# A four-layer gated block on one core: six expert numbers per integer, tile scales in pieces, and another place for two loads

## The chip, the cores and the metric

The kernel runs on one core of a Trainium2 chip. The core has five engines that run side by side and wait for each other through semaphores: TensorE (PE in the rows), VectorE (DVE), ScalarE (ACT), GpSimd (POOL) and SyncE (SP), whose queue issues most of the transfers. Times are device microseconds (us) of that core; a number for a kernel is the median of its runs.

## The reference

The input `x` is 4 x 256 tokens of 256 numbers. Four sublayers each add `tanh(gate) * f(layernorm(x))` to it: cross-attention to 64 keys, a feed-forward layer with quantised rows and ternary weights, a second cross-attention with int8 rows, and a mixture of experts. The last one matters most here:

```python
router_logits = x @ gate_w.T
routing_probs = softmax(router_logits)
topk_w, topk_idx = top_k(routing_probs, 4)            # 4 of 16 experts for each token
topk_w = topk_w / topk_w.sum(-1, keepdims=True)
shared = silu_mul(x @ shared_gate_up.T, 704) @ shared_down.T
shared = shared * sigmoid(x @ shared_gate_vec.T)
def step(acc, ew):                                    # for each of the 16 experts
    w_gu, w_d, cw = ew
    h = silu_mul(x @ w_gu.T, 176)
    return acc + h @ w_d.T * cw[:, None]
return shared + sparse
```

## The kernel before

**Dense part.** The first three sublayers work on 8 tiles of 128 tokens, in 4 batches of 2. Their stages (`h_tr`, `q0`, `exp0`, `f_up`, `x1` and so on) are written down once, in the text `ORDER`. Each engine walks through that text and emits its own share of each stage, so a word that changes place moves instructions only on the engines that have work in that stage. `ehi:e` (ScalarE) and `elo:e` (VectorE) split the weights of expert `e` into a high and a low 16-bit part (L863, L1352); `weights1` prepares the second attention's weights (L902, L905 on ScalarE); `max_tr0:b` copies transposed maxima (L830) and `exp0:b` takes exponentials (L838); `f_tr:b` copies transposed feed-forward rows (L797), and `f_act:b` runs Silu and Gelu (L958, L961).

**Routing and the shared expert.** Each token goes to 4 experts. Its row is scattered (L744) into the tensor `xs` in HBM, grouped by expert and padded to tiles of 128 rows: `NT` = 47 tiles, numbered 0 to 46. Meanwhile the shared expert is computed in 12 steps (TensorE L1954 to L1970, ScalarE L1001, VectorE L1585 and L1593), and between them `tile_tables` works out which expert each tile belongs to. It packs four expert numbers of four bits into one integer, 12 integers in all (L1486 to L1489), and sets `tab_ready`.

**Tile stage.** TensorE reads all 12 integers into registers (`value_load`, L2061), then runs tiles 0 and 1 and the last shared product, then a loop. Iteration `i` of it does `gate_up(i+1)` (six matmuls, L2023 to L2025, from the weights of that tile's expert), `hidden_columns(i-1)` (three transposes, L2035 to L2037) and `tile_down(i-2)` (five matmuls, L2054 to L2058). `gate_up(i)` waits for `hl_done` of tile `i-2`. ScalarE takes Silu of the gate half (L1022), the high part of the product (L1029) and, as `evac_out`, the scaled output (L1037). VectorE multiplies gate and up (L1627), takes the low part (L1647) and copies the transposed rows (L1654). GpSimd scatters each output tile into the tensor `ys` in HBM (L781). There are four output buffers, so `evac_out(i)` waits until the scatter of tile `i-4` has landed.

**Input of the tiles.** SP loads the rows of two tiles at a time with a transposing DMA (L584) into four buffers; the transfer for tiles `j` and `j+1` waits until tile `j-7` has been through `gate_up`. The expert's numbers of each row (`meta`) come in two further loads, for tiles 0 to 7 and for the rest.

**Tile scales.** `combine(first, last)` makes, for a range of tiles, each row's weight (`cwt`, which `evac_out` multiplies by) and its target row (`tok`, which the scatter reads): two products (L1634, L1636), two sums (L1637, L1639) and three small steps (L1640 to L1642) on VectorE. It runs for tiles 0 to 7 in iteration 0 and for tiles 8 to 46 in iteration 4 of VectorE's loop. `base(half)` (L1619) adds the shared expert's output to `X` for half of the tokens.

**Slots.** Each token has four slots in `ys`. The slots of the first half of the tokens are complete once tile 30 is written, and SP loads them (2 x 1 MB, `parts[0]`, into the tile called PT) after the transposing load for tiles 40 and 41. VectorE adds them up (`add_parts`, L1659 to L1667, one instruction in each of four iterations for batch 0, four after the loop for batch 1). The second half's slots (4 x 512 KB into `early`) are loaded after the last tile has been written, and added by GpSimd (L786) and VectorE (L1696 to L1700); then the output goes out.

## Time and profile before

| what | us |
|---|---|
| median of 3 runs | 448.43 (447.34 to 449.55) |
| profiled execution, whole | 446.29 |
| its span, from the first to the last instruction | 444.5 |
| TensorE busy | 329.1 (74%) |
| VectorE busy | 311.8 (70%) |
| ScalarE busy | 214.3 (48%) |
| GpSimd busy | 175.7 (40%) |
| chain of waits: TensorE 43%, VectorE 30%, ScalarE 9%, issue 9%, DMA 5% | 444.5 |

The busy share is an average over stages with different limits, so it does not say what bounds any one of them. The chain of waits is the sequence of work that ended last, followed back from the last instruction; "issue" in it is time in which an engine waited for nothing that the profile shows. In the rows, a number in square brackets is idle time of the engine just before the instruction, with what ended it.

### The profile page before, as it was taken

The page shows a single profiled execution, that of the slowest core. Times are in us where ns is not written, and L with a number is a line of the kernel's source. Part 1 is how long each engine was busy: PE and PEld are TensorE (multiplying, and loading weights), DVE is VectorE, ACT ScalarE, POOL GpSimd, SP SyncE. Part 2 cuts the span into 40 slices and gives each one's busy share as a digit, 9 for nine tenths or more (in the row PEclk, how much of TensorE's full clock was granted, in tenths as well). Part 3 has the DMA queues.
Part 4 walks back from the last instruction along what each step waited for, and adds up shares of the span by engine and source line. Part 5 has one row for each costly group of instructions (what it writes and reads, how often), then busy time and mean ns, then how long its engine had stood idle before and what let it go on. Part 6 is the DMA issues. An engine that isn't in the chain of part 4 may idle for free.

```text
span 444.5 us, 7182 instructions
## 1 busy us (share of the span) xinstructions
PE 329.1 (74%) x2083; PEld 232.7 (52%) x2088; DVE 311.8 (70%) x811; ACT 214.3 (48%) x411; POOL 175.7 (40%) x270
## 2 busy tenths in 40 slices
PE   0759897775596564768889958999937799997810
PEld 0546685444384333646759835556515477775500
DVE  2789739959887989898874774888736655554534
ACT  1204435489964796653325424544513366665510
POOL 2550418610304432130402167887501355654532
PEclk9988689898588866887968856999969899999975
DMA  6995750377574000820900202356492367679353
GB/s 197 415 328 135 219 187 33 98 240 234 184 236 152 1 1 21 325 119 1 280 2 1 92 2 107 121 163 233 147 150 63 96 157 166 156 156 272 108 189 142
DMA packets 76453, 65.91 MB, mean 148 GB/s; under 512 B 49952, under 2 KB 68512, under 8 KB 75648
## 3 DMA queue, kind: packets, MB, share of 16 engines
q1 hardware_dynamic: 72624, 54.57, 43.0%
q0 software_dynamic: 3792, 10.88, 6.9%
q8 instruction: 19, 0.31, 0.3%
q14 instruction: 18, 0.15, 0.1%
HBM read 33.66 MB, written 27.18 MB: 137 GB/s over the span
## 4 chain that ended last, share of the span: by engine, by line
PE 43%; DVE 30%; ACT 9%; issue 9%; DMA 5%; POOL 2%; SPq 1%; DVEq 0%; ACTq 0%; POOLq 0%
PE ps L1751 4%; PE ps L1816 3%; PE ps L2023 3%; DVE mx L1201 3%; PE ps L2024 3%; PE ps L2025 3%; DMA early<-xs 2%; PE ps L1807 2%; PE ps L1737 2%; DVE early L1276 2%; DVE early L1280 2%; PE ps L1954 2%; DVE bst L1070 1%; PE ps L1956 1%; PE ps L1955 1%
## 5 line engine op out<-in xcount | busy, mean ns | idle before, releaser
L781 POOL DMA_INDIRECT ys<-qhl,mid x47 | 47.2, 1005 | 61.7 <-ACT qhl L1037 45.9
L1647 DVE TENSOR_TENSOR late<-hT,late 128x176 f16<-128x176 f32 x47 | 16.9, 359 | 34.8 <-ACT late L1029 34.8
L2023 PE MATMUL ps<-early 128*128 x94 | 30.7, 326 | 13.8 <-issue 7.1
L744 POOL DMA_INDIRECT xs<-early,mid x32 | 34.2, 1069 | 10.3 <-issue 9.5
L646 POOL TENSOR_SCALAR ve<-mv 128x2 f32<-128x2 f32 x16 | 4.8, 303 | 82.8 <-DVE mv L1073 82.6
L1037 ACT ACTIVATE qhl<-ps,wT 128x256 f32<-128x256 f32 x47 | 22.3, 474 | 21.7 <-PE ps L2058 19.8
L2024 PE MATMUL ps<-early 128*128 x94 | 30.3, 323 | 0.0
L2025 PE MATMUL ps<-early 128*128 x94 | 30.3, 322 | 0.0
L1201 DVE TENSOR_REDUCE mx<-ps 128x8 bf16<-128x512 f32 x32 | 20.4, 684 | 5.9 <-PE ps L1767 5.8
L1029 ACT ACTIVATE late<-hT 128x176 f16<-128x176 f32 x47 | 18.4, 393 | 10.3 <-DVE hT L1627 10.3
L1022 ACT ACTIVATE hT<-ps 128x176 f32<-128x176 f32 x47 | 14.8, 315 | 17.8 <-PE ps L2025 15.6
L1790 PE MATMUL ps<-qhl,early 128*128 128x256 f16 x64 | 20.2, 315 | 3.1 <-ACT PT L838 3.1
L2023 PEld LDWEIGHTS ps<-early 128*128 128x128 f16 x94 | 9.4, 100 | 23.1 <-issue 18.6
L1791 PE MATMUL ps<-qhl,early 128*128 128x256 f16 x64 | 19.9, 311 | 0.0
L1792 PE MATMUL ps<-qhl,early 128*128 128x256 f16 x64 | 19.7, 308 | 0.0
L1954 PE MATMUL ps<-xhl,late 128*128 128x512 f16 x48 | 18.8, 392 | 1.0 <-ACT xhl L797 0.6
L1793 PE MATMUL ps<-mT,negs 128*128 128x256 bf16 x64 | 19.5, 305 | 0.0
L1627 DVE SCALAR_TENSOR_TENSOR hT<-ps,hT 128x176 f32<-128x176 f32 x47 | 15.5, 330 | 5.7 <-ACT hT L1022 5.7
L797 ACT ACTIVATE hT<-ps 128x256 f32<-128x256 f32 x24 | 8.4, 380 | 22.8 <-PE ps L1716 22.6
L1001 ACT ACTIVATE qhl<-oo 128x512 f16<-128x512 f32 x12 | 7.6, 630 | 23.7 <-DVE oo L1585 23.7
L1654 DVE COPY late<-ps 128x384 f16<-128x384 f16 x47 | 16.6, 356 | 3.3 <-PE ps L2037 3.2
L1956 PE MATMUL ps<-xhl,late 128*128 128x512 f16 x48 | 18.7, 389 | 0.0
(313 smaller groups left out, 1087.3 us busy)
## 6 DMA issues: line engine op xcount, KB each, us to landing
early<-wx SPq DMA_DIRECT2D x10, 608.0 KB, 5.7
xs<-xhl SPq DMA_DIRECT2D x5, 1152.0 KB, 5.4
wx<-late SPq DMA_DIRECT2D x5, 608.0 KB, 3.3
wx<-xhl SPq DMA_DIRECT2D x5, 608.0 KB, 3.5
late<-experts SPq DMA_DIRECT2D x6, 384.0 KB, 4.4
early<-w SPq DMA_DIRECT2D x2, 1024.0 KB, 11.3
PT<-ys SPq DMA_DIRECT2D x2, 1024.0 KB, 6.8
early<-ys SPq DMA_DIRECT2D x4, 512.0 KB, 5.0
```

Source lines behind the costliest of these rows:

```text
L744: gp.indirect_dma_start(xs, bass.IndirectOffsetOnAxis(idx[:, t, k:k + 1], 0), XRi[:, t, :], None, bounds_check=XROWS - 1).then_inc(scat_do ...
L781: gp.indirect_dma_start(ys, bass.IndirectOffsetOnAxis(tok[:, i:i + 1], 0), oev[:, i % NOUT, :], None, bounds_check=TOP * B * S + NT * P - ...
L1037: nc.scalar.activation(oev[:, i % 4, :], ps[:, 6 + i % 2, 0:D], ACT.Copy, scale=cwt[:, i:i + 1]).then_inc(out_evac, 1)
L1201: v.tensor_reduce(mx[:, u, :].rearrange("p (i c k) -> p c i k", i=4, k=2)[:, c], ps[:, c, :].rearrange("p (i k m) -> p i k m", i=4, k=2), ...
L1790: mm(o, high, qh[:, b % 2, c, :], start=True, stop=False)
L1791: mm(o, high, ql[:, b % 2, c, :], start=False, stop=False)
L1792: mm(o, low, qh[:, b % 2, c, :], start=False, stop=False)
L1954: mm(ps[:, bank, :], wpart(wh, slot, k, j), xhl[:, 0, k, tok], start=k == 0, stop=False)
L1956: ins = mm(ps[:, bank, :], wpart(wl, slot, k, j), xhl[:, 0, k, tok], start=False, stop=k == KC - 1)
L2023: mm(o, x(0, k), w(0, k), start=k == 0, stop=False)
L2024: mm(o, x(1, k), w(0, k), start=False, stop=False)
L2025: ins = mm(o, x(0, k), w(1, k), start=False, stop=k == KC - 1)
```

## The change

There are four parts.

1. **Packing.** Six expert numbers go into one integer instead of four, so there are 8 integers instead of 12. VectorE makes them in 5 fused steps instead of 3. TensorE reads one before tile 0, and one at the start of each of the iterations 1 to 7.
2. **Tile scales in pieces.** `combine` becomes a generator over three ranges of tiles (0 to 7, 8 to 26, 27 to 46), with three pieces for each range; VectorE's loop runs one piece in each of the iterations -1 to 7. `evac_out` waits for the third range from tile 27 on. `base(1)` moves between the product and the low part of tile 1.
3. **Slots of the first half.** SP loads them behind all transposing loads. VectorE adds both batches up after its loop (8 instructions), and SP stores the second batch's output after it has issued the loads of the second half's slots.
4. **Early order.** Some words of `ORDER` change place.

```diff
-NQ = -(-NT // 4)
+PACK = 6
+NQ = -(-NT // PACK)
...
-            o_tr:0 exp0:1 h_rows:2 weights1 ehi:1 elo:1 pv0:1 o0:1 h_tr:2 go:0 x1:0 keys1 q0:2 o_tr:1 qb0:2 go:1
+            o_tr:0 exp0:1 h_rows:2 ehi:1 weights1 elo:1 pv0:1 o0:1 h_tr:2 go:0 x1:0 keys1 q0:2 o_tr:1 qb0:2 go:1
...
             for j in range(4, NT, 2):
                 transpose_rows(j)
-                if NTA + NXR <= j < NTA + NXR + 2:
-                    sp.wait_ge(cw_ready, 2)
-                    for i in range(NTA - NOUT, NTA):
-                        sp.wait_ge(*written(i))
-                    for b in range(2):
-                        load(parts[0][:, TPB * b:TPB * (b + 1)], yv[:, TPB * b:TPB * (b + 1)], ld_batch[b])
+            sp.wait_ge(cw_ready, 3)
+            for i in range(NTA - NOUT, NTA):
+                sp.wait_ge(*written(i))
             for b in range(2):
-                sp.wait_ge(fin_done, b + 1)
-                load(ov[:, b], yo[:, TPB * b:TPB * (b + 1), :], st_out)
+                load(parts[0][:, TPB * b:TPB * (b + 1)], yv[:, TPB * b:TPB * (b + 1)], ld_batch[b])
+            sp.wait_ge(fin_done, 1)
+            load(ov[:, 0], yo[:, 0:TPB, :], st_out)
             for i in range(NT - NOUT, NT):
                 sp.wait_ge(*written(i))
             sp.wait_ge(d_psum, NSH + NT)
             for t in range(T // 2):
                 load(parts[1][:, t], yv[:, T // 2 + t], part_load(t)[0])
+            sp.wait_ge(fin_done, 2)
+            load(ov[:, 1], yo[:, TPB:2 * TPB, :], st_out)
...
-                act.wait_ge(cw_ready, 1 if i < NXR else 2)
+                act.wait_ge(cw_ready, 1 if i < NXR else 2 if i < (NT + NXR) // 2 else 3)
...
-                step(v.scalar_tensor_tensor(quad, four[:, :, 3], float(E), four[:, :, 2], ALU.mult, ALU.add))
-                step(v.scalar_tensor_tensor(quad, quad, float(E), four[:, :, 1], ALU.mult, ALU.add))
-                v.scalar_tensor_tensor(quads, quad, float(E), four[:, :, 0], ALU.mult, ALU.add).then_inc(tab_ready, 1)
+                step(v.scalar_tensor_tensor(quad, packed[:, :, PACK - 1], float(E), packed[:, :, PACK - 2], ALU.mult, ALU.add))
+                for j in range(PACK - 3, 0, -1):
+                    step(v.scalar_tensor_tensor(quad, quad, float(E), packed[:, :, j], ALU.mult, ALU.add))
+                v.scalar_tensor_tensor(quads, quad, float(E), packed[:, :, 0], ALU.mult, ALU.add).then_inc(tab_ready, 1)
...
-            def combine(first, last):
+            def combine(groups):
+                for first, last in groups:
+                    i = slice(first, last)
+                    dve.wait_ge(ld_raw[first > 0], 16 * (NS // 2 + 1))
+                    done(v.tensor_tensor(ge[:, i, 0:E], meta[:, i, E:2 * E], oh[:, i, :], ALU.mult))
+                    yield
+                    a = done(v.tensor_tensor(oh[:, i, :], meta[:, i, 0:E], oh[:, i, :], ALU.mult))
+                    dve.wait_ge(pre, a)
+                    b = done(v.tensor_reduce(etf[:, i], ge[:, i, 0:E], axis=AX.X, op=ALU.add))
+                    yield
+                    v.tensor_reduce(cwt[:, i], oh[:, i, :], axis=AX.X, op=ALU.add)
+                    dve.wait_ge(pre, b)
+                    step(v.scalar_tensor_tensor(padded[:, i], etf[:, i], 0.0, own[:, i], ALU.is_equal, ALU.mult))
+                    step(v.scalar_tensor_tensor(etf[:, i], etf[:, i], -1.0, padded[:, i], ALU.add, ALU.add))
+                    v.tensor_copy(tok[:, i], etf[:, i]).then_inc(cw_ready, 1)
+                    yield
...
+            tile_scales = combine(((0, NXR), (NXR, (NT + NXR) // 2), ((NT + NXR) // 2, NT)))
             base(0)
             for i in range(-1, NT + 1):
-                if i == 0:
-                    base(1)
                 if 0 <= i - 1:
                     evac_hidden(i - 1)
                 if 0 <= i + 1 < NT:
                     tile_product(i + 1)
+                    if i == 0:
+                        base(1)
                     tile_low(i + 1)
-                if i == 0:
-                    combine(0, NXR)
-                elif i == 4:
-                    combine(NXR, NT)
-                elif i == NT - 5:
-                    dve.wait_ge(base_done, T)
-                    dve.wait_ge(ld_batch[0], 32)
-                    sums = add_parts(0, TPB, parts[0][:, 0:TPB])
-                if NT - 5 <= i < NT - 1:
-                    next(sums)
+                if i < 8:
+                    next(tile_scales)
...
-            four_experts = [pe.value_load(quads[0:1, q:q + 1], min_val=0, max_val=E ** 4 - 1) for q in range(NQ)]
+            numbers = []
+            def load_numbers():
+                q = len(numbers)
+                numbers.append(pe.value_load(quads[0:1, q:q + 1], min_val=0, max_val=E ** PACK - 1))
...
+            load_numbers()
             pe.wait_ge(we_ready, 16 * (sum(tails) + 1 + NE))
             pe.wait_ge(h32_done, NSH - 1)
...
             for i in range(1, NT + 2):
+                if i < NQ:
+                    load_numbers()
                 if i + 1 < NT:
                     gate_up(i + 1, expert(i + 1))
```

What stands in a row on the engines at the places that the prediction speaks of follows. Line numbers differ by a few between the two kernels, as the change adds lines.

TensorE from the last TENSOR_LOAD (one `value_load` from `wT`, the tile that holds the integers) to the first matmuls of tile 0, in the kernel before. Eleven more such pairs stand directly ahead.

```order
935 L2061 TENSOR_LOAD wT
936 L2061 ISA x2
937 L2023 REGISTER_ALU [waits ld_xs0,h32_done,we_ready]
938 L2023 ISA
939 L2023 MATMUL ps<-early 128x352
940 L2024 MATMUL ps<-early 128x352
```

The same place in the changed kernel, and the start of iteration 2 of the loop (`gate_up(3)`), where a load stands ahead of the wait for `hl_done`.

```order
913 L2062 TENSOR_LOAD wT [waits tab_ready]
914 L2062 ISA x2
915 L2019 REGISTER_ALU [waits ld_xs0,h32_done,we_ready]
916 L2019 ISA
917 L2019 MATMUL ps<-early 128x352
...
965 L2033 MATMUL ps<-idh,late 128x128
966 L2062 TENSOR_LOAD wT
967 L2062 ISA x2
968 L2019 REGISTER_ALU [waits hl_done]
```

Eleven loads have left the place ahead of tile 0, and seven stand singly in the iterations 1 to 7.

VectorE around the tile scales of tiles 8 to 46, in the kernel before (iteration 4 of its loop): all seven instructions stand between the low part of tile 5 and the copy that iteration 5 begins with.

```order
534 L1647 TENSOR_TENSOR late<-hT,late 128x176 [waits hh_done]
535 L1634 TENSOR_TENSOR PT<-PT,wT 128x39x16 [waits ld_raw1]
536 L1636 TENSOR_TENSOR wT<-PT,wT 128x624 [waits pre]
537 L1637 TENSOR_REDUCE wT<-PT 128x39
538 L1639 TENSOR_REDUCE wT<-wT 128x39 [waits pre]
539 L1640 SCALAR_TENSOR_TENSOR wT<-wT 128x39
540 L1641 SCALAR_TENSOR_TENSOR wT<-wT 128x39 [waits qsmall]
541 L1642 CAST mid<-wT 128x39 [waits qsmall]
542 L1654 COPY late<-ps 128x384 [waits d_psum,ht_psum]
```

The changed kernel, iterations 2 to 4 of the same loop, with the three pieces for tiles 8 to 26.

```order
529 L1637 TENSOR_TENSOR PT<-PT,wT 128x19x16 [waits ld_raw1]
530 L1660 COPY late<-ps 128x384 [waits ht_psum]
...
533 L1639 TENSOR_TENSOR wT<-PT,wT 128x304
534 L1641 TENSOR_REDUCE wT<-PT 128x19 [waits pre]
535 L1660 COPY late<-ps 128x384 [waits d_psum,ht_psum]
...
538 L1643 TENSOR_REDUCE wT<-wT 128x19
539 L1645 SCALAR_TENSOR_TENSOR wT<-wT 128x19 [waits pre]
540 L1646 SCALAR_TENSOR_TENSOR wT<-wT 128x19 [waits qsmall]
541 L1647 CAST mid<-wT 128x19 [waits qsmall]
```

One run of seven has become three runs of one, two and four instructions, on half the tiles, and the same again for tiles 27 to 46.

SP's queue at the end, in the kernel before and then in the changed kernel. PT receives the first half's slots, `early` the second half's.

```order
141 L584 DMA_TRANSPOSE early<-xs 128x4x256 x19
142 L473 DMA PT<-ys 128x2048 x2
143 L584 DMA_TRANSPOSE early<-xs 128x4x256 x2
144 L584 DMA_TRANSPOSE early<-xs 128x4x128
145 L473 DMA out<-oo 128x2x256 x2
146 L473 DMA early<-ys 128x1024 x4
```

```order
141 L585 DMA_TRANSPOSE early<-xs 128x4x256 x21
142 L585 DMA_TRANSPOSE early<-xs 128x4x128
143 L474 DMA PT<-ys 128x2048 x2
144 L474 DMA out<-oo 128x2x256
145 L474 DMA early<-ys 128x1024 x4
146 L474 DMA out<-oo 128x2x256
```

The two slot loads have moved behind the last three transposing loads, and one store behind the four later slot loads.

## Rows read from the trace of the kernel before

**Rows 1.** Busy time, granted clock and DMA share of four stretches.
```profile
core 0: us, PE busy (x) PEld busy (x) DVE busy (x) ACT busy (x) POOL busy (x), PEclk, DMA share, GB/s
322.90:330.00 7.10, 0.01 (x1) 0.02 (x2) 3.05 (x7) 0.63 (x1) 0.00 (x0) 0.73 1.38 126
330.00:333.00 3.00, 3.00 (x11) 1.58 (x12) 0.34 (x1) 0.62 (x2) 0.00 (x0) 0.50 1.34 176
...
350.30:353.40 3.10, 3.04 (x14) 1.95 (x15) 1.28 (x5) 0.86 (x3) 1.05 (x1) 0.50 0.12 42
353.40:399.50 46.10, 46.10 (x392) 32.83 (x391) 25.07 (x83) 30.22 (x84) 26.25 (x27) 1.00 0.66 150
```

**Rows 2.** TensorE's register loads on line 2061: ns min/median/max, first and last start.
```profile
L2061 PEldq TENSOR_LOAD <-wT x12: 294/300/493, 321.5 to 329.0; - x12
```

**Rows 3.** TensorE by time: start, length; tiles 0, 40, 41, 42, 46.
```profile
322.59 0.27 PE L1970 MATMUL ps<-late,qhl 128*128 128x256 f16 x1
329.99 0.47 PE L2023 MATMUL ps<-early 128*128 x1 [7.13 <-issue]
...
404.75 0.31 PE L2023 MATMUL ps<-early 128*128 x1
...
408.01 0.32 PE L2023 MATMUL ps<-early 128*128 x1 [1.48 <-DVE late L1647]
...
411.93 0.32 PE L2023 MATMUL ps<-early 128*128 x1 [2.14 <-DMA early<-xs]
...
418.78 0.32 PE L2023 MATMUL ps<-early 128*128 x1
```

**Rows 4.** SP's queue in order of time, 318 to 332 us: start, length.
```profile
321.51 0.57 SPq L473 DMA_DIRECT2D PT<-xs  x1
...
323.83 0.58 SPq L473 DMA_DIRECT2D PT<-xs  x1
324.46 7.52 SPq L584 DMA_TRANSPOSE early<-xs  x2
```

**Rows 5.** DMA issues from 315 to 345 us: KB, us to landing.
```profile
PT<-xs SPq DMA_DIRECT2D x1, 624.0 KB, 8.2
PT<-xs SPq DMA_DIRECT2D x1, 128.0 KB, 3.6
```

**Rows 6.** VectorE in order of time: base(0), products of tiles 3, 9, 39, combine.
```profile
325.00 1.65 DVE L1619 SCALAR_TENSOR_TENSOR X<-ps,sg,X 128x256 f32<-128x256 f32 x4
...
340.49 0.33 DVE L1627 SCALAR_TENSOR_TENSOR hT<-ps,hT 128x176 f32<-128x176 f32 x1
341.28 0.36 DVE L1647 TENSOR_TENSOR late<-hT,late 128x176 f16<-128x176 f32 x1 [0.47 <-ACT late L1029]
...
345.04 0.80 DVE L1634 TENSOR_TENSOR PT<-PT,wT 128x624 f32<-128x624 f32 x1
...
355.01 0.33 DVE L1627 SCALAR_TENSOR_TENSOR hT<-ps,hT 128x176 f32<-128x176 f32 x1
...
404.68 0.33 DVE L1627 SCALAR_TENSOR_TENSOR hT<-ps,hT 128x176 f32<-128x176 f32 x1
```

**Rows 7.** The chain of waits from 400 us on: start, length, what.
```profile
400.36 11.04 DMA early<-xs
...
420.27 0.68 DVE PT L1664
...
426.60 2.45 DMA ys<-qhl,mid
...
429.18 3.71 DMA early<-ys
```

**Rows 8.** DMA issues from 399 to 413 us: KB, us to landing.
```profile
PT<-ys SPq DMA_DIRECT2D x2, 1024.0 KB, 6.8
```

**Rows 9.** VectorE in order of time: a packing step, and an early expert's low part.
```profile
313.25 0.18 DVE L1488 SCALAR_TENSOR_TENSOR wT<-wT 128x12 f32<-128x12 f32 x1
...
57.76 1.43 DVE L1352 SCALAR_TENSOR_TENSOR xhl<-late,xhl 128x1216 f16<-128x1216 f32 x1 [4.64 <-ACT xhl L863]
```

More of the change, by code:

```diff
@@ L247, in flamingo_kernel @@
         etf = wTl[:, 752:752 + NT]
-        four = wTl[:, 752:752 + 4 * NQ].rearrange("p (q j) -> p q j", j=4)
+        packed = wTl[:, 752:752 + PACK * NQ].rearrange("p (q j) -> p q j", j=PACK)
         quad = wTl[:, 800:800 + NQ]
@@ L353, in flamingo_kernel @@
             ternary max_tr0:0 q0:1 qb0:1 exp0:0 ehi:0 max0:1 pv0:0 h_stats:2 h_stats:3 max_tr0:1 elo:0 o0:0
-            o_tr:0 exp0:1 h_rows:2 weights1 ehi:1 elo:1 pv0:1 o0:1 h_tr:2 go:0 x1:0 keys1 q0:2 o_tr:1 qb0:2 go:1
-            h_rows:3 h_tr:3 f_rows:0 ehi:2 x1:1 values1 ehi:3 f_tr:0 elo:2 f_up:0 f_act:0 max0:2 f_rows:1 q0:3
-            max_tr0:2 elo:3 qb0:3 f_tr:1 exp0:2 max0:3 f_stats:0 f_up:1 ehi:4 ehi:5 f_act:1 elo:4 f_norm:0
-            max_tr0:3 ehi:6 pv0:2 f_stats:1 f2_rows:0 o0:2 o_tr:2 exp0:3 elo:5 f2_int:0 f2_tr:0 pv0:3 f_norm:1
+            o_tr:0 exp0:1 h_rows:2 ehi:1 weights1 elo:1 pv0:1 o0:1 h_tr:2 go:0 x1:0 keys1 q0:2 o_tr:1 qb0:2 go:1
+            h_rows:3 h_tr:3 f_rows:0 ehi:2 x1:1 values1 ehi:3 f_tr:0 elo:2 f_up:0 f_act:0 max0:2 max_tr0:2
+            f_rows:1 q0:3 elo:3 qb0:3 exp0:2 f_tr:1 max0:3 f_stats:0 f_up:1 ehi:4 f_act:1 elo:4 f_norm:0 ehi:5
+            ehi:6 pv0:2 f_stats:1 max_tr0:3 f2_rows:0 o0:2 o_tr:2 exp0:3 elo:5 f2_int:0 f2_tr:0 pv0:3 f_norm:1
             ehi:7 elo:6 o0:3 go:2 f2_rows:1 elo:7 x1:2 f2_int:1 ehi:8 o_tr:3 elo:8 f_rows:2 go:3 f_tr:2 x1:3
-            f_up:2 down:0 ehi:9 f_rows:3 f_act:2 x2:0 f2_tr:1 x_rows:0 f_tr:3 f_up:3 f_stats:2 f_act:3 down:1
-            f_norm:2 x2:1 x_tr:0 q1:0 x_rows:1 f_stats:3 x_tr:1 elo:9 qb1:0 max1:0 max_tr1:0 f2_rows:2 f2_int:2
+            f_up:2 down:0 f_rows:3 ehi:9 f_act:2 x2:0 f2_tr:1 x_rows:0 f_tr:3 f_up:3 f_stats:2 f_act:3 down:1
+            f_norm:2 x2:1 x_tr:0 q1:0 x_rows:1 f_stats:3 x_tr:1 qb1:0 elo:9 max1:0 max_tr1:0 f2_rows:2 f2_int:2
             q1:1 qb1:1 exp1:0 f2_tr:2 down:2 f_norm:3 x2:2 f2_rows:3 x_rows:2 pv1:0 max1:1 x_tr:2 o1:0 max_tr1:1
@@ L1628, in tile_product @@
                                        ALU.mult, ALU.mult).then_inc(h32_done, 1)
-            def combine(first, last):
-                i = slice(first, last)
-                dve.wait_ge(ld_raw[first > 0], 16 * (NS // 2 + 1))
-                a = done(v.tensor_tensor(ge[:, i, 0:E], meta[:, i, E:2 * E], oh[:, i, :], ALU.mult))
-                dve.wait_ge(pre, a)
-                a = done(v.tensor_tensor(oh[:, i, :], meta[:, i, 0:E], oh[:, i, :], ALU.mult))
-                b = done(v.tensor_reduce(etf[:, i], ge[:, i, 0:E], axis=AX.X, op=ALU.add))
-                dve.wait_ge(pre, b)
-                v.tensor_reduce(cwt[:, i], oh[:, i, :], axis=AX.X, op=ALU.add)
-                step(v.scalar_tensor_tensor(padded[:, i], etf[:, i], 0.0, own[:, i], ALU.is_equal, ALU.mult))
-                step(v.scalar_tensor_tensor(etf[:, i], etf[:, i], -1.0, padded[:, i], ALU.add, ALU.add))
-                v.tensor_copy(tok[:, i], etf[:, i]).then_inc(cw_ready, 1)
+            def combine(groups):
[14 more added lines that the diff above has]
+                    yield
             def tile_low(i):
@@ L1677, in _ @@
                     tile_product(i + 1)
+                    if i == 0:
+                        base(1)
                     tile_low(i + 1)
-                if i == 0:
-                    combine(0, NXR)
-                elif i == 4:
-                    combine(NXR, NT)
-                elif i == NT - 5:
-                    dve.wait_ge(base_done, T)
-                    dve.wait_ge(ld_batch[0], 32)
-                    sums = add_parts(0, TPB, parts[0][:, 0:TPB])
-                if NT - 5 <= i < NT - 1:
-                    next(sums)
-            dve.wait_ge(ld_batch[1], 32)
-            for _ in add_parts(TPB, TPB, parts[0][:, TPB:2 * TPB]):
-                pass
+                if i < 8:
+                    next(tile_scales)
+            dve.wait_ge(base_done, T)
+            for b in range(2):
+                dve.wait_ge(ld_batch[b], 32)
+                add_parts(TPB * b, TPB, parts[0][:, TPB * b:TPB * (b + 1)])
             for t in range(T // 2):
@@ L2060, in _ @@
             pe.wait_ge(tab_ready, 1)
[L2061 removed]
+            numbers = []
+            def load_numbers():
+                q = len(numbers)
+                numbers.append(pe.value_load(quads[0:1, q:q + 1], min_val=0, max_val=E ** PACK - 1))
             def expert(i):
[L2064 removed]
+                return (numbers[i // PACK] >> (4 * (i % PACK))) & (E - 1)
+            load_numbers()
             pe.wait_ge(we_ready, 16 * (sum(tails) + 1 + NE))
```

7 lines of the change are left out of this document (1 added, 6 removed).

## The prediction

> **What bounds the kernel.** I read the busy time by stretch first, then the chain of waits, then the instructions in order of time at the two ends of the tile stage. From 353.4 to 399.5 us TensorE is busy for the whole 46.1 us at the full clock, 2.4 GHz [rows 1]. The products of tiles 9 and 39 start at 355.01 and 404.68 [rows 6], so a tile costs 49.67 / 30 = 1.66 us there, and nothing can be gained but TensorE work. Around that stretch TensorE waits in four places:
>
> - Ahead of tile 0: the last shared matmul starts at 322.59 and lasts 0.27, and tile 0 starts at 329.99, after 7.13 us idle that no other engine ended [rows 3]. TensorE's sequencer is reading 12 numbers there, the first from 321.5, the last from 329.0 [rows 2]: 7.5 / 11 = 0.68 us each.
> - After it: the clock stands at 0.50 (1.2 GHz) from 330.0 to 333.0, following that idle time, and again from 350.3 to 353.4, following the tile scales [rows 1].
> - Tile scales: products of tiles 3 and 9 are 14.52 us apart, not 6 x 1.66 = 9.96 [rows 6].
> - End: tiles 40 to 46 take 14.03 us, not 9.96. Tile 41 comes 3.26 us after tile 40 and tile 42 another 3.92 later, the latter after a wait for its transposing load [rows 3]. That wait heads the chain there, with 11.04 us from its issue at 400.36 [rows 7]; the 2 MB of slot loads, issued just ahead, take 6.8 us each [rows 8].
>
> The sum is made against the profiled execution: span 444.5, whole 446.3, which is 2.1 under the median of 448.43.
>
> **Packing.** Five fused steps for three: two more of 0.18 [rows 9] with their gaps, +0.4 us, in VectorE's row of shared-expert work with nothing beside them (0 to 0.5).
>
> With one load ahead of tile 0, the sequencer is free at about 321.5 + 0.7 = 322.2, before the last matmul ends at 322.9. What is late next is the first transposing load. It stands directly ahead of the small `meta` load, which is issued at 321.51 [rows 4] and lands 3.6 later [rows 5], so it lands between 321.5 and 325.1. I take 323.5, so tile 0 comes about 6.4 us sooner. VectorE then limits. `base(0)` ends at 326.65 [rows 6] as before; product to low part is 0.8 [rows 6]; the product of tile 1 falls at about 328.1, `base(1)` (1.65 again) ends at 329.8, the low part at 330.4, two small pieces and tile 2 follow, and the product of tile 3 comes at about 333.6 against 340.49: **-6.9**. The third transposing load agrees with that. It is issued at 324.46, behind the large `meta` load, which lands at 323.83 + 8.2 = 332.0 [rows 4, 5]; tile 4 can start at about 333.3. Had the first one landed at 325.1, 5 would be left; with no wait at all, 7.1.
>
> The seven loads in the loop take 7 x 0.68 = 4.8 us of the sequencer. The first of the twelve starts at 321.5 while TensorE works on until 322.9 [rows 2, 3], so a load runs beside matmuls that are already queued, and in iterations 1 to 7 TensorE waits for VectorE anyway. I take **+0.5** (0 to 4.8). `gate_up` and all behind it on TensorE are queued behind each load, and ScalarE's Silu waits for them.
>
> **Tile scales.** An undisturbed turn of VectorE's loop, product to product with its wait for ScalarE, is about 1.33 us (0.8 from product to low part [rows 6], two instructions more). A piece adds to it. Half of the 0.80 us for 624 numbers [rows 6] is about 0.42 per large operation; the pieces are 0.42, 0.95 and 1.0, their turns 1.75, 2.3 and 2.3. Two ranges make 12.7 us where 14.52 stood: **-1.8**. The bounds are 0 (the clock falls again and eats it) and 14.52 - 9.96 = 4.6 (all pieces hidden). `evac_out` of tile 27 needs the third range, made in iteration 7, long before. `base(1)` is in the sum above.
>
> **Slots.** The last three transposing loads no longer queue behind 2 MB. Tile 42's interval was 3.92; 1.66 of it is its own and some 0.3 comes from late outputs, which leaves 2.0. The 1.6 us ahead of tile 41 is something else: `evac_out` waits until the scatter four tiles back has landed, and the scatters share the DMA engines with the slot loads. It only comes later, around tile 44, since the loads are issued once tile 39 has been through `gate_up`. So **-2.3**, with the 0.3 by which a sum on VectorE lengthened the turn of tile 46 (bounds 0 and 4.1, the whole excess).
>
> The sums leave the loop. Of those, 0.68 at 420.27 and one like it two instructions later stand in the chain [rows 7]: **-1.4** (0 to -2). They now come as 8 x 0.69 = 5.5 us after the loop. Their cover is the last scatter's landing (2.45) and the first slot load of the second half (3.71) [rows 7], behind a scatter that itself starts 3 us after VectorE's last copy: 9 us. If that cover were gone, 5.5 us would be added. SP's store of batch 0 now comes just after the last tile and that of batch 1 behind the four slot loads, where nothing waits for it but the end.
>
> **Early order.** `ehi:1` moves ahead of `weights1` on ScalarE. VectorE's low part of expert 1, at 57.76, had waited 4.64 us for it [rows 9] and normalises the second batch after it; it can start 1.6 sooner, of which TensorE's own work leaves 0.9. The swaps of `max_tr0`, `exp0`, `f_tr` and `ehi:5` trade places on a ScalarE that is nearly full there. I take **-0.5** for all of it. No row has those orders; one wait of this kind costs 1 to 2 us, so I bound it at -2.5 and +2.
>
> Sum: 0.4 - 6.9 + 0.5 - 1.8 - 2.3 - 1.4 - 0.5 = -12.0. The profile would show 434.3, the median 448.4 - 12.0 = **436.4 us**.
>
> **Two rules of the Trainium skill speak against this.** Low clock follows the idle time [rows 1]. By the Trainium skill, TensorE: Matmul & The Clock Gate, section HAM oscillation, a loop of short bursts with waits between them keeps falling to the low clock; by that rule, the trace agreeing so far, iterations 1 to 7 would run at 1.2 GHz, as in rival C. The slot loads and scatters slow each other [rows 3, 8]. By DMA: Bandwidth & Descriptors of the Trainium skill, section Issuing engines are not separate DMA queues, transfers from SP and GpSimd interleave on the same engines, so moving a load moves the contention and does not end it; that is rival B.
>
> **Rivals.**
>
> A, the start is handed on. The transposing loads land late when TensorE no longer gives them 7 us, and VectorE's pieces fill the rest. For it: DMA share 1.38 from 322.9 to 330.0 [rows 1]. Against: their issue does not depend on TensorE. The start gives 4 instead of 6.9, the scales 0: 436.4 + 4.7 = 441.
>
> B, contention at the end. The loads fall on the last seven tiles, whose scatters are on the way to the end; the end gives nothing (2.3 + 1.4 lost): 440.1.
>
> C, slower. Each load in the loop waits until TensorE is empty, so that all 4.8 us show (+4.3), and the clock falls for tiles 1 to 7. TensorE starts 11 matmuls in 3.0 us at 0.50 and 392 in 46.1 us at the full clock [rows 1], so a tile's 1.66 us about double, 7 tiles 11.6. 436.4 + 15.9 = 452.3. It is slower than before once these two cost over 12.0. Against it: the first load ran beside matmuls [rows 2, 3].
>
> D, the early order costs its upper bound and more, 3 us, as ScalarE's exponentials now stand ahead of the feed-forward copies: 440.
>
> **Chances.** Forecast 0.55, A 0.16, B 0.14, D 0.08, C 0.04; 0.03 for more gain than forecast, to the bounds (430). The range 430.5 to 443 leaves out C and combinations of A, B and D. A measurement can tell about 0.5% from no change, so 446.2 to 450.7 is "same". Faster 0.94, same 0.03, slower 0.03.
>
> **What would show it.** Eight TENSOR_LOADs, one ahead of tile 0; TensorE idle under 1.5 us ahead of tile 0 instead of 7.13; products of tiles 3 and 9 about 12.7 apart; no wait for a transposing load near tile 42, but one of about 1.5 us behind `evac_out` near tile 44; VectorE's eight sums done before the second half's slots land. Wrong would be: TensorE idle in iterations 1 to 7 with no engine ending it (C), tile 0 waiting for a DMA beyond 325 (A), or tiles 40 to 46 still taking 14 us (B).

## The result and the profile after

The changed kernel takes 430.03 us (429.39 to 432.63, 4 runs) where the kernel before, beside it, takes 448.57 us. The ratio is 0.960 (95% interval 0.955 to 0.965). A second comparison on another chip gave 429.95 against 445.99 us and a ratio of 0.964 (0.960 to 0.969), so the gain is 16 to 18.5 us by the medians. The forecast was 436.4 us, a gain of 12.0, with a range of 430.5 to 443. The direction was right, the gain was a third to a half larger than forecast, and the time lies 0.5 us below the low end of the range.

The profiled execution takes 429.39 us, its span 427.6 us. That is 16.9 us less than the profiled execution before. First the tile stage's beginning: busy time, granted clock (PEclk) and DMA share by stretch, in the trace of the changed kernel.

```profile
core 0: us, PE busy (x) PEld busy (x) DVE busy (x) ACT busy (x) POOL busy (x), PEclk, DMA share, GB/s
318.90:324.00 5.10, 3.30 (x24) 2.19 (x24) 3.94 (x11) 1.51 (x4) 0.00 (x0) 1.00 1.20 175
324.00:330.00 6.00, 3.77 (x29) 2.42 (x30) 4.96 (x19) 2.27 (x6) 0.17 (x1) 1.00 0.77 128
...
339.00:342.00 3.00, 2.60 (x22) 1.72 (x21) 2.46 (x10) 1.50 (x4) 1.26 (x3) 1.00 0.52 124
...
345.00:386.00 41.00, 41.00 (x350) 29.09 (x348) 22.58 (x75) 27.02 (x75) 23.35 (x25) 1.00 0.68 158
```

Both stretches at 0.50 of [rows 1] are gone: the clock stays at 1.00 (2.4 GHz) although TensorE is busy for only 3.77 of 6.00 us from 324 to 330. From 345 to 386 us it has no idle time, as in the busy stretch before.

TensorE in order of time at tiles 0, 2, 3 and 4 (start, length, then idle time before and what ended it):

```profile
319.36 0.32 PE L2019 MATMUL ps<-early 128*128 x1 [0.52 <-DMA early<-xs]
...
324.02 0.32 PE L2019 MATMUL ps<-early 128*128 x1 [1.36 <-DVE late L1653]
...
326.29 0.32 PE L2019 MATMUL ps<-early 128*128 x1 [1.04 <-DVE late L1653]
...
329.24 0.32 PE L2019 MATMUL ps<-early 128*128 x1 [1.17 <-DMA early<-xs]
```

The group of its register loads (ns min/median/max, first and last start):

```profile
L2062 PEldq TENSOR_LOAD <-wT x8: 298/305/498, 317.4 to 336.1; - x8
```

The idle 7.13 us ahead of tile 0 [rows 3] are 0.52 us now, ended by the first transposing load. After that TensorE waits for VectorE and once, at tile 4, for the third transposing load. The eight loads begin at 317.4, under the last shared matmuls.

VectorE in order of time: the products of tiles 0, 3, 9, 39 and 46, and the first and the last of the eight sums.

```profile
322.53 0.33 DVE L1629 SCALAR_TENSOR_TENSOR hT<-ps,hT 128x176 f32<-128x176 f32 x1
...
328.64 0.33 DVE L1629 SCALAR_TENSOR_TENSOR hT<-ps,hT 128x176 f32<-128x176 f32 x1
...
341.74 0.33 DVE L1629 SCALAR_TENSOR_TENSOR hT<-ps,hT 128x176 f32<-128x176 f32 x1
...
391.10 0.33 DVE L1629 SCALAR_TENSOR_TENSOR hT<-ps,hT 128x176 f32<-128x176 f32 x1
...
403.81 0.33 DVE L1629 SCALAR_TENSOR_TENSOR hT<-ps,hT 128x176 f32<-128x176 f32 x1
...
405.94 0.68 DVE L1665 TENSOR_TENSOR X<-X,PT 128x512 f32<-128x512 f32 x1
...
410.65 0.69 DVE L1670 TENSOR_TENSOR oo<-X,PT 128x512 f32<-128x512 f32 x1
```

These answer to [rows 6]. The sums end at 411.34, well ahead of the second half's first slot load at 416.17. The end, first SP's queue (start, length):

```profile
392.02 1.64 SPq L474 DMA_DIRECT2D PT<-ys  x2
```

These two loads in the list of DMA issues (KB, us to landing):

```profile
PT<-ys SPq DMA_DIRECT2D x2, 1024.0 KB, 8.4
```

ScalarE's `evac_out` with its wait, in order of time:

```profile
399.16 0.47 ACT L1038 ACTIVATE qhl<-ps,wT 128x256 f32<-128x256 f32 x1 [1.50 <-DMA ys<-qhl,mid]
```

The chain of waits (start, length, what):

```profile
392.63 6.43 DMA ys<-qhl,mid
...
409.83 2.41 DMA ys<-qhl,mid
...
412.39 3.76 DMA early<-ys
```

TensorE no longer waits for a transposing load here; the chain goes through a scatter that takes 6.43 us beside the 2 MB of slot loads. The 1.50 us for which `evac_out` waits on it are the forecast's stall of about 1.5 us; the product of tile 44 comes late by it, and TensorE waits ahead of tile 45:

```profile
400.65 0.32 PE L2019 MATMUL ps<-early 128*128 x1 [1.02 <-DVE late L1653]
```

### The profile page after: what moved, and what is told of

It is laid out like the page before. It is cut to its first block, busy times and chain, and to the rows that moved or that the text cites. A ratio compares the mean times of both kernels' runs of the same rounds, so it can differ in the third digit from the quotient of the medians.

```text
span 427.6 us, 7183 instructions
## 1 busy us (share of the span) xinstructions
PE 323.8 (76%) x2083; PEld 230.0 (54%) x2088; DVE 312.0 (73%) x820; ACT 214.6 (50%) x411; POOL 172.5 (40%) x270
## 4 chain that ended last, share of the span: by engine, by line
DVE 27%; PE 19%; issue 18%; POOL 15%; ACT 10%; DMA 7%; SPq 2%; POOLq 0%; ACTq 0%; DVEq 0%
POOL ys L782 6%; POOL xs L745 5%; PE ps L1803 3%; DVE mx L1202 3%; PE ps L1747 3%; DMA early<-xs 2%; DMA ys<-qhl,mid 2%; PE ps L1812 2%; ACT mid L849 2%; DVE bst L1071 2%; DMA early<-proj 1%; SPq L474 1%; ACT early L959 1%; PE ps L1712 1%; DVE early L1277 1%
## 5 line engine op out<-in xcount | busy, mean ns | idle before, releaser
L1653 DVE TENSOR_TENSOR late<-hT,late 128x176 f16<-128x176 f32 x47 | 16.9, 360 | 32.5 <-ACT late L1030 32.5
L2019 PE MATMUL ps<-early 128*128 x94 | 29.6, 315 | 6.8 <-DVE late L1653 4.2
L1038 ACT ACTIVATE qhl<-ps,wT 128x256 f32<-128x256 f32 x47 | 22.3, 474 | 21.1 <-PE ps L2054 17.0
L2021 PE MATMUL ps<-early 128*128 x94 | 29.4, 312 | 0.0
L2020 PE MATMUL ps<-early 128*128 x94 | 29.3, 312 | 0.0
L1786 PE MATMUL ps<-qhl,early 128*128 128x256 f16 x64 | 19.6, 306 | 3.2 <-ACT PT L839 3.1
L1030 ACT ACTIVATE late<-hT 128x176 f16<-128x176 f32 x47 | 18.5, 393 | 6.7 <-DVE hT L1629 6.4
L1950 PE MATMUL ps<-xhl,late 128*128 128x512 f16 x48 | 18.7, 390 | 1.4 <-issue 0.8
L1787 PE MATMUL ps<-qhl,early 128*128 128x256 f16 x64 | 19.3, 302 | 0.0
L1788 PE MATMUL ps<-qhl,early 128*128 128x256 f16 x64 | 19.3, 302 | 0.0
L1951 PE MATMUL ps<-xhl,late 128*128 128x512 f16 x48 | 18.7, 389 | 0.0
L1952 PE MATMUL ps<-xhl,late 128*128 128x512 f16 x48 | 18.7, 389 | 0.0
L1803 PE MATMUL ps<-V,PT 128*128 128x34 f32 x128 | 17.8, 305 | 1.0 <-DVE X L1311 1.0
L1747 PE MATMUL ps<-hT,wT 128*128 128x256 f32 x32 | 14.5, 632 | 5.2 <-ACT hT L798 4.7
```

The lines of the kernel that those rows point to most:

```text
L1038: nc.scalar.activation(oev[:, i % 4, :], ps[:, 6 + i % 2, 0:D], ACT.Copy, scale=cwt[:, i:i + 1]).then_inc(out_evac, 1)
L1747: ins = mm(ps[:, bank, c * S:(c + 1) * S], w[:, k, c * P:(c + 1) * P], hT[:, k, b * S:(b + 1) * S], start=k == 0, stop=k == KC - 1)
L1786: mm(o, high, qh[:, b % 2, c, :], start=True, stop=False)
L1787: mm(o, high, ql[:, b % 2, c, :], start=False, stop=False)
L1788: mm(o, low, qh[:, b % 2, c, :], start=False, stop=False)
L1803: ins = mm(ps[:, bank, VW * j:VW * (j + 1)], PT[:, b % 2, i, c, u * P:(u + 1) * P], V[layer][:, b, j, :], start=True, stop=True)
```

## One table for all executions

Ahead of the tile stage single executions differ by chance as well as by the change. So each trace is cut at the same instructions: VectorE's first low part of the queries (q), its last product of the shared experts (h), the products of tiles 3, 9, 39 and 46 (p3 to p46), and the end. Figures are us between two marks; go is VectorE's first `X` of stage go, counted from q. Stage is h to p46. Order names the list of the early stages.

```
run                          order  q      q-go   q-h     h-p3   p3-9   9-39   39-46  p46-end  stage
before                       old    19.61  46.60  303.40  17.48  14.52  49.67  16.46  23.33    98.13
before_new_order             new    20.80  44.59  300.66  17.52  14.54  49.65  15.13  23.38    96.84
before_ehi1_only             ehi:1  20.66  44.22  300.36  17.51  14.52  49.68  16.45  23.31    98.16
before_other_swaps           others 19.82  46.52  300.38  17.70  14.63  49.62  16.86  23.35    98.81
after                        new    19.64  43.23  299.33   9.67  13.10  49.36  12.71  23.76    84.84
after_again                  new    19.42  43.26  296.46   9.67  12.46  49.36  12.83  24.28    84.32
after_old_order              old    21.88  46.35  303.37   9.66  12.39  49.38  13.32  23.77    84.75
after_reads_ahead            new    19.70  43.35  299.48  14.89  12.33  49.34  13.00  24.06    89.56
after_scales_at_once         new    20.95  44.39  300.72   9.66  15.37  49.65  13.56  23.81    88.24
after_slots_midway           new    20.43  43.34  299.45   9.67  12.68  49.37  18.86  23.76    90.58
after_slots_old_place        new    20.53  44.44  300.77   9.66  12.39  49.35  15.85  23.80    87.25
after_slots_apart            new    22.29  43.61  299.76   9.67  12.45  49.36  12.98  23.75    84.46
after_pieces_inside          new    20.95  43.97  300.18   8.40  11.90  49.69  13.48  23.75    83.47
after_inside_reads_spread    new    20.76  43.26  299.39   8.30  11.32  50.82  13.55  24.26    83.99
```

Read down a column: what no edit touches repeats to 0.2 us in h-p3, to 0.1 in 9-39, to 0.7 in p3-9, to some 1.7 in 39-46, and varies by 3 us in q and 4 in q-h. The variation of q is chance, that of q-h in good part. VectorE's first query row in two executions, the changed kernel and the changed kernel with the old order, ahead of anything that any edit moves:

```profile
19.42 0.75 DVE L1534 SCALAR_TENSOR_TENSOR qhl<-ps,qhl 128x256 f16<-128x256 f32 x2 [1.08 <-ACT qhl L819]
```

```profile
21.88 0.76 DVE L1534 SCALAR_TENSOR_TENSOR qhl<-ps,qhl 128x256 f16<-128x256 f32 x2 [1.90 <-ACT qhl L819]
```

The same kernel twice, the first profiled execution of the changed kernel and the second (`after_again`), differs in q-h too: the second reached h 3.1 us sooner. The difference arises in one place. Between go and h (q-h less q-go) twelve of the fourteen executions take 256.1 to 257.0 us; `after_again` takes 253.2 and `before_other_swaps` 253.9. From 236 to 250 us the granted clock was 0.76 in each of the twelve, 0.88 in `after_again` and 0.95 in `before_other_swaps`. TensorE was busy for at least 13.87 of these 14 us in all of them, so in the twelve the slow matmuls did not come right behind idle time. An example is a run of 32 narrow matmuls on line 1803 in the first execution of the changed kernel, at an earlier place and then at this one, 8 us after the last wait that its trace shows on TensorE (at 226.0 us):

```profile
188.35 3.73 PE L1803 MATMUL ps<-V,PT 128*128 128x34 f32 x32 [0.97 <-DVE X L1311]
...
234.31 5.04 PE L1803 MATMUL ps<-V,PT 128*128 128x34 f32 x32
```

What decides between the two clocks there stays open; no edit goes with it. A whole time therefore prices a term of 1 to 2 us badly; the columns behind h do it well.

## Experiments

**The early order.** Ahead of h the two profiles stand 4.02 us apart, where the forecast had 0.1. Theory S: the list did that. Rival: it did 0.5 and the rest is chance or comes from elsewhere. Three kernels are the one before with only its list changed: all of it, one swap, and the rest.

```diff
-            o_tr:0 exp0:1 h_rows:2 weights1 ehi:1 elo:1
+            o_tr:0 exp0:1 h_rows:2 ehi:1 weights1 elo:1
```

> The kernel before with nothing changed but the list of the early stages, which is the changed kernel's. Theory S (the list alone gave what the two traces show ahead of the tile stage, VectorE's start of the shared experts' last part 4.0 us earlier): 4.2 us faster than before, ratio 0.991; VectorE's low part of expert 1 starts near 55.5 instead of 57.76 and f_act's Relu of ScalarE near 81.7 instead of 85.7. Theory P (the prediction's size was right, and the other 3.7 us come from elsewhere in the changed kernel or from the clock of one profiled execution): 0.5 us faster, ratio 0.999.

Measured: 443.6 against 446.7 us, ratio 0.9967 (0.9935 to 1.0000). The two medians alone would give 0.993: the ratio is not their quotient, and here the two differ by 1.6 us.

> The kernel before with one swap: ehi:1 stands ahead of weights1, all else in the old order. Theory S1 (this swap carries most of it, since TensorE's go:0 matmuls come 1.7 us sooner and then no longer run at 1.2 GHz, 3.5 us instead of 5.2): 3.3 us faster, ratio 0.9925, and a granted clock of about 1.0 from 58 to 64 us. Theory P1 (the prediction's 0.9): ratio 0.998. Theory R (the other swaps carry it): ratio 1.000.

Measured: 443.84 us, ratio 0.9943 (0.9913 to 0.9973).

> The kernel before with the new list, except that ehi:1 stays behind weights1. Theory S1: 0.7 us faster (0.5 to 1), ratio 0.998, since only what the traces show after 64 us is left. Theory R (these swaps carry it): 3 to 4 us faster, ratio 0.992. Rival D of the prediction (they cost time because exponentials stand ahead of feed-forward copies): up to 3 us slower, ratio 1.005.

Measured: 447.51 us, ratio 1.0026 (0.9998 to 1.0054).

So the one swap carries the gain, as theory S1 has it, and the other swaps together gain nothing in time. The size in time is 1.5 us for the whole list and 2.5 for the swap by the ratios, 3.1 and 2.9 by the medians, all under the 4.2 and 3.3 that I expected from the two profiles. The table's q-h by itself would mislead: with the other swaps alone it is 300.38, as short as with the one swap, but that is one of the two executions with the higher clock from 236 to 250 us. The mechanism shows in TensorE's matmuls of go:0, in order of time, and in the stretch from 58 to 64 us. First the kernel before:

```profile
60.16 2.05 PE L1901 MATMUL ps<-early,hT 128*128 128x256 f32 x4 [0.90 <-DVE oo L1213]
62.00 1.68 PE L1903 MATMUL ps<-early,oT 128*128 128x256 f32 x4
```

```profile
58.00:64.00 6.00, 5.10 (x23) 4.19 (x23) 2.70 (x7) 0.94 (x3) 0.00 (x0) 0.72 0.65 184
```

Then the kernel with the swap:

```profile
60.47 1.03 PE L1901 MATMUL ps<-early,hT 128*128 128x256 f32 x4
61.33 1.03 PE L1903 MATMUL ps<-early,oT 128*128 128x256 f32 x4
```

```profile
58.00:64.00 6.00, 6.00 (x41) 5.59 (x41) 2.94 (x8) 2.10 (x5) 1.16 (x1) 1.00 0.72 194
```

Without the swap TensorE idles 0.90 us for VectorE, which had waited for `ehi:1`, and then works at a granted clock of 0.72 in the stretch; the first four matmuls take 2.05 us. With it there is neither, and the four take 1.03. This is q-go in the table: 46.35 to 46.60 without the swap, 44.2 to 44.6 with it in the kernel before, 43.2 to 44.4 in the changed one. In the two kernels shown the wait and the low clock went together. Whether any wait of this length does that, these rows don't show, and from 236 to 250 us the clock was low without one. The undoing on the changed kernel sets `ORDER` back to the old list:

> The changed kernel with the old list of the early stages. Theory O (the list is worth the same 1.5 to 2.5 us here as alone): 1.5 to 2.5 us slower than the changed kernel, ratio to before 0.964 to 0.966. Theory S (4 us, as the two profiles read): 4 us slower, 0.969. Theory N (the list is worth nothing, all by chance): as the changed kernel.

Measured: 434.92 us, ratio 0.9730 (0.9683 to 0.9777), against 0.9644 for the changed kernel beside the same kernel before: 0.0086 x 446 = 3.8 us, and 5.0 by the medians. Each of the two ratios is uncertain by 0.005. So this lies nearer to theory S than to theory O, which it does not exclude; theory N is out. By the marks, q-go is 2 to 3 us longer with the old list, and go to h 0.5 to 0.9 us (256.80 and 257.02 in both kernels with the old list, 256.07 to 256.33 in the other ten that ran at the lower clock there). The list is thus worth 1.5 to 5 us; nearer than that these runs don't say.

**The changed kernel again.**

> The changed kernel itself once more, beside the kernel before on the same chip and in the same call as its variants, since the kernel before took 443.4 to 451.2 us in 26 executions and single profiles differ by 2 to 3 us ahead of the tile stage. If the first comparison stands: ratio 0.960 (0.955 to 0.965), about 18 us faster. If the 4.0 us that the two profiles show ahead of the tile stage were partly chance, as the orders alone (ratios 0.9967 and 0.9943) suggest: 0.962 to 0.966.

Measured: 429.95 us, ratio 0.9644 (0.9596 to 0.9693), in the band of the second theory but with an interval that holds the first ratio as well.

**The numbers ahead of tile 0.** All eight loads stand ahead of tile 0 again:

```diff
-            load_numbers()
+            for _ in range(NQ):
+                load_numbers()
...
-                if i < NQ:
-                    load_numbers()
```

> The changed kernel with all eight packed numbers read ahead of tile 0 and none in the loop. Eight reads of 0.68 us end at 317.4 + 5.4 = 322.8 us, tile 0 starts there instead of 319.36, and its product falls behind base(0)'s end at 322.5 to about 324.6. Theory T (a read in the loop costs nearly nothing, the start is worth what was priced): 1.6 us slower than the changed kernel (2.1 of the start less 0.5 of reads), 431.6. Theory U (reads in the loop cost their full 0.68 us, 4.8 in all): 2.7 us faster than the changed kernel, 427.3. Theory V (the idle time ahead of tile 0 also brings the low clock back, as before): 3 to 4 us slower, 433.5, and a granted clock near 0.5 in the 3 us behind tile 0's start.

Measured: 435.42 us, ratio 0.9770 (0.9741 to 0.9799), 5.4 and 5.5 us above the changed kernel's two medians, beside other executions of the kernel before: more than any theory had. Its trace, first TensorE at tile 0, then the group of its loads, then the stretch behind:

```profile
323.55 0.47 PE L2019 MATMUL ps<-early 128*128 x1 [4.51 <-issue]
```

```profile
L2062 PEldq TENSOR_LOAD <-wT x8: 293/306/492, 317.6 to 322.6; - x8
```

```profile
324.00:330.00 6.00, 6.00 (x29) 3.58 (x27) 1.76 (x6) 1.43 (x4) 0.00 (x0) 0.59 0.75 118
```

Counted from h, tile 0 comes 4.0 us later, where 3.4 had been expected. Then the granted clock is 0.59 for 6 us, and the product of tile 3 is 5.2 us late (14.89 against 9.67). That is theory V, with a larger size. The loads cost the loop little: p3-9 is 12.33 without them and 12.4 to 13.1 with them.

**Tile scales at once.** The ranges are two again; the waits of ScalarE and SP for them are counted to match, in lines not shown here.

```diff
...
-            tile_scales = combine(((0, NXR), (NXR, (NT + NXR) // 2), ((NT + NXR) // 2, NT)))
+            tile_scales = combine(((0, NXR), (NXR, NT)))
...
-                if i < 8:
-                    next(tile_scales)
+                if i in (0, 4):
+                    for _ in range(3):
+                        next(tile_scales)
```

> The changed kernel with the tile scales made as before, in two ranges, in iterations 0 and 4, each in one go. Theory T (the pieces are worth what the profiles show between the products of tiles 3 and 9, 14.52 against 13.10 us): 1.4 us slower than the changed kernel, and products of tiles 3 and 9 some 14.5 us apart or more, since the reads in the loop (0.8 us between these tiles, by the run with the reads ahead) stay. Theory V (VectorE's work in that stretch is what counts, however it is cut): no change, since the sum of its work from tile 0 to tile 9 is the same. Theory W (the clock falls again behind the long piece, as it did before from 350.3 to 353.4): 3 us slower, with a granted clock under 1.00 around tile 8.

Measured: 435.27 us, ratio 0.9735 (0.9686 to 0.9783). The trace gives p3-9 as 15.37 against 12.4 to 13.1, 2.3 to 3.0 us, plus 0.3 up to tile 39. The whole tile stage is 3.4 to 3.9 us longer (88.24 against 84.3 to 84.8); the rest of the 5.3 us between the medians is not explained by it. Theory W holds. The first of VectorE's four long operations, in order of time, and then two stretches:

```profile
336.44 0.80 DVE L1637 TENSOR_TENSOR PT<-PT,wT 128x624 f32<-128x624 f32 x1
```

```profile
339.00:342.00 3.00, 0.74 (x6) 0.41 (x6) 2.36 (x9) 1.10 (x4) 0.46 (x1) 0.97 0.56 134
342.00:345.00 3.00, 3.00 (x14) 1.91 (x15) 0.96 (x3) 0.65 (x2) 1.05 (x1) 0.50 0.12 44
```

TensorE works 0.74 of 3 us while VectorE makes the scales, and the next 3 us are at 0.50. In the changed kernel the same stretch, 339 to 342, has TensorE busy for 2.60 us at 1.00. Cutting the work in pieces did not lessen it; it kept TensorE going, and that kept the clock.

**Where the slots are loaded.** Two kernels put the slot loads back into the loop over the transposing loads. The first has them one transposing load earlier than the kernel before had, ahead of the last four and not, as the expectation says, of the last three:

```diff
             for j in range(4, NT, 2):
+                if NTA + NXR <= j < NTA + NXR + 2:
...
+                        load(parts[0][:, TPB * b:TPB * (b + 1)], yv[:, TPB * b:TPB * (b + 1)], ld_batch[b])
                 transpose_rows(j)
```

> The changed kernel with the first half's slot loads issued where they were, ahead of the last three transposing loads; the eight sums stay behind the loop. Theory E (the move was worth the wait ahead of tile 42): 2.0 to 2.3 us slower than the changed kernel, the products of tiles 39 and 46 14 us apart instead of 12.7, with TensorE waiting for a transposing load near tile 42. Rival B of the prediction (contention only moves): no change, within 0.3 us. In both, tile 41's wait of 1.6 us behind evac_out is back near tile 41.

Measured: 437.07 us, ratio 0.9801 (0.9753 to 0.9849), 39-46 is 18.86. The second has them behind `transpose_rows(j)`, at the place of the kernel before:

> The changed kernel with the first half's slot loads exactly where the kernel before had them, behind the transposing load of tiles 40 and 41 and ahead of the last three; the run before this one had them one transposing load earlier, ahead of four. Theory E (what is moved ahead of the slots no longer waits; tile 42's load is the one that waits here): products of tiles 39 and 46 some 15.5 to 16.5 us apart as in the kernel before, against 12.7 to 13.6, so 2.5 to 3.5 us slower than the changed kernel, and TensorE waits 2 us for the load of tile 42 and 1.5 us behind evac_out near tile 41. Rival B of the prediction: no change. If the 5.9 us of the other place came from something that this place shares (SP waiting for a scatter with transposing loads behind it): 5 us or more slower.

Measured: 432.99 us, ratio 0.9683 (0.9640 to 0.9726), 39-46 is 15.85, 2.5 to 3.1 us over the changed kernel's (12.71 and 12.83, and 13.32 with the old order). TensorE's waits in the first, and in the second:

```profile
396.98 0.47 PE L2020 MATMUL ps<-early 128*128 x1 [5.14 <-DMA early<-xs]
```

```profile
396.66 0.32 PE L2020 MATMUL ps<-early 128*128 x1 [1.95 <-DVE late L1654]
...
400.39 0.32 PE L2020 MATMUL ps<-early 128*128 x1 [1.95 <-DMA early<-xs]
```

Theory E holds. One transposing load more behind the slots makes it 3 us worse, since then tile 40 waits and not tile 42.

**The slots in two parts.** The second batch's load waits for tile 39's scatter.

```diff
             for b in range(2):
+                if b:
+                    sp.wait_ge(*written(NT - 2 * NOUT))
```

> The changed kernel with the second batch's slot load held until tile 39's scatter has landed (about 3 us later), so that 1 MB and not 2 MB meet the scatters at once. Theory A (evac_out's wait of 1.5 us near tile 43 comes from the 2 MB): it falls to 0 to 0.8, products of tiles 39 and 46 about 12 us apart instead of 12.7 to 13.6; 0.8 us faster. Rival (the scatters wait for the DMA engines as long in two parts as in one): same time, two waits of 0.7 us. In both the second batch's sums still end ahead of the second half's first slot load.

Measured: 431.94 us, ratio 0.9658 (0.9616 to 0.9700); 39-46 is 12.98. ScalarE's `evac_out` and what it waited for:

```profile
401.86 0.47 ACT L1040 ACTIVATE qhl<-ps,wT 128x256 f32<-128x256 f32 x1 [1.78 <-DMA ys<-qhl,mid]
...
408.41 0.47 ACT L1040 ACTIVATE qhl<-ps,wT 128x256 f32<-128x256 f32 x1 [0.88 <-DMA ys<-qhl,mid]
```

Theory A fails: the wait is 1.78 us and not under 0.8. The rival holds in time, with no gain, though its two waits of 0.7 us are in fact one of 1.78 and two of 0.9.

**Pieces in VectorE's gap.** VectorE waits 0.47 us for ScalarE between product and low part in every turn. This kernel puts `base(0)` and the pieces there.

```diff
-            base(0)
...
-                    if i == 0:
-                        base(1)
+                    if i < 1:
+                        base(i + 1)
+                    if i >= 0:
+                        next(tile_scales, None)
                     tile_low(i + 1)
-                if i < 8:
-                    next(tile_scales)
```

> The changed kernel with each piece of the tile scales, and base(0), between a tile's product and its low part, where VectorE waits 0.47 us for ScalarE in every turn, and no longer behind the low part. Theory V (VectorE's work plus this wait is what bounds tiles 0 to 9): six turns between the products of tiles 3 and 9 shorten by up to 0.47 each, to 10.4 us from 12.4 to 13.1, and tile 4's transposing load, which lands at 328.8, keeps what is won ahead of it to about 0.3; 2.5 us faster than the changed kernel, ratio to before 0.958. Rival T (the low part comes later by what the piece is longer than the wait, TensorE's next gate_up waits for it, and nothing is won): as the changed kernel, 12.7 apart.

Measured: 430.10 us, ratio 0.9634 (0.9589 to 0.9678). The trace has h-p3 as 8.40 against 9.67 and p3-9 as 11.90 against 12.4 to 13.1, so 1.8 to 2.5 us, a little under theory V's; but half or more of it comes ahead of tile 3's product, where theory V had 0.3, and p3-9 did not fall to 10.4. 0.33 goes back up to tile 39 and 0.2 to 0.8 at the end. The stage is 1 us shorter, too little for the times to show: the ratio is not theory V's 0.958.

> The kernel with the pieces between product and low part, and the seven later numbers no longer read in iterations 1 to 7 but one each in iterations 4, 10, 16, 22, 28, 34 and 40, ahead of the first tile that needs it, so five of them where TensorE has no idle time at all. Theory Q (the sequencer reads while TensorE works through what is queued): products of tiles 9 and 39 stay 49.4 to 49.7 us apart, and tiles 3 to 9 are 0 to 0.8 us closer than the 11.9 of the run before. Rival C2 (a read costs its 0.68 us wherever TensorE is the bound): 49.4 + 5 x 0.68 = 52.8 us between the products of tiles 9 and 39, and the kernel 2.5 to 3 us slower. Time by theory Q: 428 us beside a kernel before of 447, ratio 0.956 to 0.960, where the median of the changed kernel was 0.960 and 0.964 in its two comparisons.

The edit to the kernel of the run before is one line:

```diff
-                if i < NQ:
+                if i % PACK == PACK - 2 and len(numbers) < NQ:
```

Measured: 430.24 us, ratio 0.9593 (0.9545 to 0.9640), the same as the changed kernel. The five loads between tiles 9 and 39 cost 50.82 - 49.69 = 1.13 us, 0.23 each: between theory Q's nothing and rival C2's 0.68. p3-9 gives 0.58 back. No version beats the changed kernel by what can be measured.

## Why the prediction was right, and where not

By the marks, before and after: up to h -4.02, h-p3 -7.81, p3-9 -1.42, 9-39 -0.31, 39-46 -3.75, p46-end +0.43; the sum is -16.9. The forecast in the same places was -0.1, -6.9, -1.3, 0, -3.7, 0.

- **Early order: the term that was mis-sized.** "I take -0.5 for all of it", bounds -2.5 and +2; the two profiles show about 4, with the packing's +0.4 in it, and the runs 1.5 to 5. The 0.9 us for `ehi:1` was right as a wait: TensorE's idle 0.90 us is that. What I left out is what follows it, go:0's matmuls at the low clock. Rows at both levels stood in the trace for the tile stage, and I did not read the same for this stretch. Rival D (the exponentials stand ahead of the copies, +3) did not come; the swaps it spoke of measured +1.2 us alone, with an interval from -0.1 to 2.4.
- **Start, -6.9 forecast, -7.81 measured.** The steps held, with the times moved by the 4.0 us up to h: tile 0 at 323.5 less 4.0 is 319.5, it came at 319.36; tile 4 at 333.3 less 4.0, it came at 329.24, each behind the named transposing load. VectorE's three turns up to tile 3's product were together 0.9 us shorter than I had them. Rival A's late loads were not there: the wait ahead of tile 0 was 0.52.
- **Seven loads in the loop, +0.5.** The run without them bounds it between 0.1 and 0.8 from tile 3 to tile 9; what they cost ahead of tile 3 no run separates. Rival C (4.8 us and the low clock) is out: the clock was 1.00 throughout. The Trainium skill, TensorE: Matmul & The Clock Gate, section HAM oscillation, describes a loop whose bursts of about 2 us are parted by DMA waits of about 3 to 5 us and which starts every burst at the low clock. The forecast carried that over as rival C to iterations 1 to 7, where the waits are only 1.0 to 1.4 us, and there it did not apply: the clock stayed at 1.00. The kernel in which TensorE idled 4.51 us agrees with it (0.59 behind the wait).
- **Tile scales, -1.8 (with the loads -1.3); -1.42 measured.** The near hit is luck in part. Of six executions with this code in p3-9, the one compared here has 13.10 and the other five 12.39 to 12.68, which is -1.8 to -2.1. And undoing the edit costs 2.3 to 3.0 us, as the low clock comes back, which the price by VectorE's work alone left out.
- **Slots, -2.3 (with the sums -3.7); -3.75 measured.** 2.5 to 3.1 by the run at the old place, so this term was too small and the next too large, and their sum came right by luck. The stall behind `evac_out` moved to tiles 44 and 45, near enough to the forecast. Rival B's contention is real, a scatter of 6.43 us and slot loads of 8.4 against 6.8 [rows 8], but it ends nothing that was gained.
- **Sums, -1.4: mis-sized too.** With the slots at the old place and the sums outside, 39-46 is 15.85, against 15.1 to 16.9 with them inside: 0.6 us under the kernel before's, no more than its spread. And p46-end grew by 0.43: the last scatter leaves GpSimd 6.02 us after the last product (409.83 - 403.81), 5.46 before [rows 7]. The sums alone were not tried.
- **Packing, +0.4.** VectorE's chain of fused steps is 1.00 us long, was 0.61:

```profile
308.80 0.17 DVE L1488 SCALAR_TENSOR_TENSOR wT<-wT 128x8 f32<-128x8 f32 x1
309.01 0.59 DVE L1490 SCALAR_TENSOR_TENSOR wT<-wT 128x8 f32<-128x8 f32 x3
309.63 0.17 DVE L1491 SCALAR_TENSOR_TENSOR wT<-wT 128x8 int32<-128x8 f32 x1
```

The case for more gain than forecast had 0.03, far too little. The largest miss, the early order, was in good part one of the clock: what came back when a short wait went was not in the price, and by the runs it belongs to the price of the reads and of the pieces as well.

## What to carry to other kernels

Where an edit closes an idle stretch of TensorE, look at the clock of the matmuls behind it as well, and let it widen the range: closing a wait of 0.90 us brought go 2.4 us forward (46.60 against 44.22), while waits of 1.0 to 1.4 us elsewhere left the clock at 1.00. Cut a long piece of another engine's work to pieces even where it doesn't get less, if TensorE idles meanwhile. And compare traces between marks: between two executions of one kernel the stretch q-h differed by 2.9 us, while the stretch after h repeated to 0.5.
